# The causal mask of an attention block added by TensorE into PSUM, in place of a masked maximum on VectorE and a select on GpSimd

## The chip, the cores and the metric

One of the eight cores of one Trainium2 chip runs the kernel. The metric is the device time of one launch in microseconds. Five engines work side by side, each with its own queue, and wait for each other on semaphores: TensorE (matmuls and weight loads), VectorE, ScalarE, GpSimd, and SyncE, which here only issues DMAs. In the profile they are PE (and PEld for weight loads), DVE, ACT, POOL and SP.

## The reference

`x` is (4, 512, 512) float32: 4 batches, 512 positions, width 512, 16 heads of 32.

```
xn = layernorm(x)
q, k, v = split(xn @ w_qkv)            # 16 heads of 32
q, k = rope(rmsnorm(q) * q_gamma), rope(rmsnorm(k) * k_gamma)
scores = q @ k.T / sqrt(32)
scores = where(k_index <= q_index, scores, -1e30)      # the causal mask
s = (softmax(scores) @ v) @ w_out
g = silu(down(silu(gate(xn)) * up(xn)))     # int weights minus 128, times a scale per row
out = x + s * g
```

The kernel keeps float32 accuracy by splitting operands into a high and a low part and running matmuls on both parts in the format fp32r.

## The kernel before, in words

**Beats.** The work is written out by hand in beats. A beat `c` is one head of attention (64 beats, 0 to 63: 4 batches of 4 groups of 4 heads), and beside it the same beat prepares later heads: the projection of beat c+7 (`project`), the rms norm and rope of c+6 and c+5, the maxima of c+4. Each engine runs the same loop `beat(r, c)` from c = -8 to 64, and what it does in which order within a beat is the order of the code. `k = c % 4` is the head in its group. In 12 of each 16 beats (c from -3 to 8, 13 to 24, 29 to 40, 45 to 56) TensorE has one or two halves of the feed-forward layer as well (`gate_half`, eight matmuls of 512 columns each); below they are called gate beats. In the others (9 to 12, 25 to 28, 41 to 44) there are the transposes of the next batch instead. In c = 20 to 23, 36 to 39 and 52 to 55 `out_proj` adds twelve matmuls of 512 columns a beat. After beat 64 comes the down projection (`down`), TensorE alone for the most part.

**Scores, twice.** Softmax needs the row maximum before the exponential. `maxima` on TensorE computes scores with the queries on the partitions (line 1096: for the block of 128 queries `qb` only the (qb+1)*128 keys that can count) into the banks `X_PS`. VectorE takes the maximum of each head's row (line 857), with the mask added on the way: the triangle of 128 by 128 at the row's end, from `msk_w`. The maximum, negated, becomes an additional row of the queries. `scores_t` on TensorE then computes the scores a second time with the keys on the partitions (line 1060), in three operations `e`, which are matmuls of 512 columns; 384 and 128; and 256. ScalarE takes the exponential twice (`exps`: once as it is, `pf`, and once rounded to fp32r, `ph`), VectorE subtracts the two (`p_low`, giving `pl`), and GpSimd sets the masked triangle of both to zero (`keep_past`, line 534: `affine_select` of both 128 by 128 triangles in one instruction, one for each of the four blocks of keys). `p_v` on TensorE multiplies them with the values (line 1075); it waits for `tri_ok`, which `keep_past` raises.

**The bank of the projection.** `project` fills the one bank `QKV_PS`. It is free again when ScalarE has squared it, VectorE has summed the squares (`squares`, `ss`), GpSimd has taken the power -1/2 (`inv_rms`, `rr`, line 514) and VectorE has multiplied (`unit_rms`, `qn`, line 815). VectorE's `unit_rms` stands behind the maxima and the first `p_low` of its beat. GpSimd's `inv_rms` stands first in its beat, behind all that GpSimd had in the beat before: `keep_past` three times, `rope`, `out_sum` (line 542) at k = 1 and `norm` (line 547) at k = 3.

**The end of attention.** At beat 57 SyncE issues 22 loads of 256 KB for the down projection, behind a `gather` that waits for `out_sum`. The DMAs that bring the last group's maxima into the queries (`qst<-mrow`) stand behind these loads in the same queue.

Of the kernel before, what the change touches and what calls it, by code (L numbers as in the profile page):

```python
# [17 lines left out]
HD = H // NH  # L18
# [29 lines left out]
AT_CG, AT_QST, AT_MX = 128384 // 4, 145248 // 4, 194656 // 4  # L48
# [25 lines left out]
def build(nc, x, w_qkv, w_out, q_gamma, k_gamma, w_gu, s_gate, s_up, w_down, s_down,  # L74
          cos_tab, sin_tab, ident, mask_w, s_dram, rd_dram, wg_dram, hf_dram, out):
    top = ExitStack()
    with top:
# [36 lines left out]
        idr = sb("idr", [P, P], F32R)  # L114
        gam = sb("gam", [P, 2, HD])
# [24 lines left out]
        pp = sb("pp", [P, 2, sum(ST_W)], F32R)  # L140
        ph, pl = pp[:, 0], pp[:, 1]
# [5 lines left out]
        msk_w = sb("msk_w", [P, N], BF16)  # L147
# [43 lines left out]
        st_full, p_ok, pl_ok, tri_ok, pv_ok, o_ev = (sem(n) for n in ("st_full", "p_ok", "pl_ok", "tri_ok", "pv_ok", "o_ev"))  # L191
# [87 lines left out]
        def _(sp):  # L279
# [203 lines left out]
        def _(pool):  # L483
# [65 lines left out]
            def beat(r, c):  # L549
# [212 lines left out]
        def _(dve):  # L762
# [75 lines left out]
            def maxima(r, c, ops):  # L838

                qb, w = c % 4, (c % 4 + 1) * P  # L840
                for o in ops:
# [11 lines left out]
                    if qb == 0 and o == 0:  # L853
                        dve.wait_ge(c_in, 16 * 5)
# [462 lines left out]
```

## Time and profile before

| | |
|---|---|
| median of 3 runs | 759.63 us (758.81 to 768.27) |
| the profiled execution | 758.81 us, span 756.8 us |
| TensorE busy | 671.8 us, 89% |
| VectorE busy | 561.1 us, 74% |
| ScalarE busy | 447.9 us, 59% |
| GpSimd busy | 395.5 us, 52% |
| granted TensorE clock, mean | 0.961 |

The span is from the first to the last instruction; the 2.0 us around it belong to the launch. All times of trace rows count from the start of the span. A busy time of TensorE has the modelled end of each matmul in it, so that a matmul of 512 columns shows 0.40 us where the next one starts 0.23 us later; the pace of TensorE is read from the starts. The row shapes of matmuls are stationary rows*columns and moving rows x columns.

### The profile page before, as it was taken

What the parts mean: (1) busy time and instruction counts of PE and PEld (TensorE: products, weight loads), DVE (VectorE), ACT (ScalarE), POOL (GpSimd) and SP (SyncE); (2) the same over time, 40 slices, a digit from 0 to 9 for tenths busy, and PEclk for the clock granted to TensorE, in tenths of its full rate; (3) what the DMA queues carried; (4) which work ended last, traced back from release to release, by engine and by line L of the source; (5) the groups of instructions that cost most, each with busy time, mean ns of one, the idle gap of its engine ahead of it and who ended that gap; (6) DMA issues with size and microseconds to landing.
All of it is one profiled execution on the core that took longest, in us unless ns stands there. A gap on an engine that the chain in (4) does not pass through costs nothing.

```text
span 756.8 us, 12510 instructions
## 1 busy us (share of the span) xinstructions
PE 671.8 (89%) x3648; PEld 561.3 (74%) x3648; DVE 561.1 (74%) x1387; ACT 447.9 (59%) x1007; POOL 395.5 (52%) x594
## 2 busy tenths in 40 slices
PE   2479998888999999899999989999999835888996
PEld 2467887677888887778888877788888724666885
DVE  2577789889888778898887788887855856555473
ACT  2354766668676666776666577767665837533231
POOL 4433657588666656686665568856544624200000
PEclk9989999999999999999999999999999965699999
DMA  8134642522333332123343331143332181478662
GB/s 275 63 125 143 203 154 71 181 67 81 98 113 100 126 105 78 57 71 106 109 122 109 104 98 37 31 139 92 120 100 69 57 305 45 151 245 302 209 226 98
DMA packets 58994, 94.39 MB, mean 125 GB/s; under 512 B 12336, under 2 KB 15152, under 8 KB 58928
## 3 DMA queue, kind: packets, MB, share of 16 engines
q1 hardware_dynamic: 58928, 93.59, 38.7%
q8 instruction: 31, 0.51, 0.3%
q14 instruction: 35, 0.29, 0.1%
HBM read 59.09 MB, written 25.82 MB: 112 GB/s over the span
## 4 chain that ended last, share of the span: by engine, by line
PE 67%; POOL 8%; DVE 7%; issue 6%; DMA 5%; SPq 4%; ACT 2%; DVEq 0%; ACTq 0%; POOLq 0%
PE bank L1138 19%; PE bank L1035 16%; PE bank L1154 7%; PE bank L1075 7%; PE bank L1114 6%; PE bank L1096 5%; PE bank L1060 4%; PE bank L1047 3%; POOL rr L514 3%; POOL pp L534 2%; POOL rb L523 1%; SPq L343 1%; POOL ra L520 1%; DMA rd_dram<-rd 1%; DMA qst<-mrow 1%
## 5 line engine op out<-in xcount | busy, mean ns | idle before, releaser
L534 POOL TENSOR_SCALAR_AFFINE_SELECT pp<-pp 128x256 fp32r<-128x256 f32 x256 | 110.3, 443 | 170.1 <-DVE pp L835 169.6
L857 DVE CUSTOM_DVE_ANT_0 bank<-bank,msk_w 128x128 f32<-128x128 f32 (+3 forms) x256 | 121.4, 510 | 54.1 <-PE bank L1096 51.4
L637 ACT ACTIVATE pf<-bank 128x512 f32<-128x512 f32 (+1 forms) x192 | 100.8, 525 | 78.9 <-PE bank L1060 65.9
L835 DVE TENSOR_TENSOR pp<-pf,pp 128x512 fp32r<-128x512 f32 (+1 forms) x192 | 132.3, 690 | 14.1 <-ACT pp L638 13.8
L514 POOL TENSOR_TENSOR rr<-ss,half 128x8 f32<-128x8 f32 x64 | 108.4, 1694 | 45.9 <-DVE ss L803 45.9
L1075 PE MATMUL bank<-pp,va 128*65 128x512 f32 (+3 forms) x512 | 105.0, 325 | 12.5 <-POOL pp L534 8.4
L1138 PE MATMUL bank<-xnt_h,wgu 128*128 128x512 f32 x352 | 98.9, 402 | 3.7 <-DVE g L885 2.3
L638 ACT ACTIVATE pp<-bank 128x512 fp32r<-128x512 f32 (+1 forms) x192 | 100.9, 525 | 0.0
L1138 PE MATMUL bank<-xnt_l,wgu 128*128 128x512 f32 x352 | 96.4, 395 | 0.0
L1075 PEld LDWEIGHTS bank<-pp,va 128*65 128x65 f32 x512 | 60.9, 143 | 31.9 <-POOL pp L534 14.7
L1138 PEld LDWEIGHTS bank<-xnt_l,wgu 128*128 128x128 f32 x352 | 66.2, 188 | 16.3
L1060 PE MATMUL bank<-qst,kst 97*128 97x512 f32 (+3 forms) x256 | 66.0, 333 | 13.6 <-DMA qst<-mrow 13.6
L1035 PE MATMUL bank<-wq_h,xnt_h 128*128 128x384 f32 x256 | 59.2, 355 | 15.7 <-DVE qn L815 14.2
L1035 PE MATMUL bank<-wq_h,xnt_l 128*128 128x384 f32 x256 | 71.9, 365 | 0.0
L1154 PE MATMUL bank<-wd,ht_h 128*128 128x512 f32 x176 | 71.1, 404 | 0.9 <-DVE ht_l L907 0.9
L1096 PE MATMUL bank<-kst,qst 96*128 96x128 f32 (+3 forms) x256 | 70.6, 347 | 1.3 <-DVE mx L857 1.2
L1138 PEld LDWEIGHTS bank<-xnt_h,wgu 128*128 128x128 f32 x352 | 61.0, 189 | 13.9 <-issue 4.7
L1154 PE MATMUL bank<-wd,ht_l 128*128 128x512 f32 x176 | 70.6, 401 | 0.0
L1060 PEld LDWEIGHTS bank<-qst,kst 97*128 97x128 f32 x256 | 50.1, 200 | 26.0 <-DMA qst<-mrow 14.1
L523 POOL TENSOR_TENSOR rb<-qn,sg 128x128 f32<-128x128 f32 x128 | 67.6, 548 | 0.0
L1047 PEld LDWEIGHTS bank<-idr,tt 128*96 128x96 f32 x512 | 49.3, 127 | 19.5 <-DVE xnt_l L797 6.0
L626 ACT ACTIVATE kst<-bank 96x512 fp32r<-96x512 f32 x64 | 38.1, 595 | 41.2 <-PE bank L1047 40.4
(80 smaller groups left out, 1273.8 us busy)
## 6 DMA issues: line engine op xcount, KB each, us to landing
wgu<-wg_dram SPq DMA_DIRECT2D x66, 256.0 KB, 2.8
hf_dram<-g SPq DMA_DIRECT2D x44, 256.0 KB, 3.1
hf_raw<-hf_dram SPq DMA_DIRECT2D x44, 256.0 KB, 5.4
wg_dram<-wgu SPq DMA_DIRECT2D x22, 256.0 KB, 3.1
xr<-x SPq DMA_DIRECT2D x16, 256.0 KB, 4.1
stage<-w_gu SPq DMA_DIRECT2D x16, 256.0 KB, 3.4
oh<-oraw SPq DMA_DIRECT2D x64, 64.0 KB, 2.0
ol<-oraw SPq DMA_DIRECT2D x64, 64.0 KB, 2.0
```

Of the source, the lines that this page charges most:

```text
L514: pool.tensor_tensor(rr[:, s, :], ss[:, s, :], half[:], ALU.pow).then_inc(rr_ok, 1)
L534: op = pool.affine_select(pp[:, :, a:a + P], pp[:, :, a:a + P], [[0, 2], [1, P]], ALU.is_ge, 0.0, base=0, channel_multiplier=-1)
L637: act.activation(pf[:, tile], bank[:, 0:w], ACT.Exp, scale=SCALE)
L638: act.activation(ph[:, tile], bank[:, 0:w], ACT.Exp, scale=SCALE).then_inc(p_ok, 1)
L835: dve.tensor_tensor(pl[:, tile], pf[:, tile], ph[:, tile].bitcast(F32), ALU.subtract).then_inc(pl_ok, 1)
L857: op = dve.tensor_tensor_reduce(bank[:, a * w:(a + 1) * w], bank[:, a * w:(a + 1) * w], msk_w[:, N - w:N], 1.0, -3.0e38, ALU.add, ALU.max, ...
L1035: op = pe.matmul(QKV_PS[:, 0:3 * GC], x_[:, k, t * P:(t + 1) * P], w_[:, k, cols], start=(a == 0), stop=(a == len(todo) - 1))
L1060: op = pe.matmul(bank[:, c0:c0 + w], kst[0:KS + 1, par, h, j * P:(j + 1) * P], qst[0:KS + 1, par, h, j * P:N], start=True, stop=True)
L1075: op = pe.matmul(PV_PS[0:VW, j * P:N], va[:, v, j, h, :], part[:, a:a + w], start=(j == 0 and part is ph), stop=(j == 2 and part is pl))
L1096: op = pe.matmul(bank[:, a * w:(a + 1) * w], qst[0:KS, par, h, qb * P:(qb + 1) * P], kst[0:KS, par, h, 0:w], start=True, stop=True)
L1138: op = pe.matmul(GU_PS[:], wgu[:, s, k, :], x_[:, k, :], start=(a == 0), stop=(a == len(todo) - 1))
L1154: op = pe.matmul(DN_PS[t][:], h_[:, m, t * P:(t + 1) * P], wd[:, m, :], start=(m == 0 and h_ is ht_h[b % 2]), stop=(m == MT - 1 and h_ is ...
```

## The change

The mask is added to the scores in PSUM by a further matmul. Behind each of the 256 matmuls of `maxima` and the 256 of `scores_t` stands one of a stationary identity in bfloat16 (`idb`, 128 by 128) and a moving triangle in bfloat16 of zeros and -1e30 (`msk_s` with queries on the partitions, `msk_t` with keys on them), 128 columns, accumulating onto the triangle's 128 columns. VectorE then takes plain maxima, one `tensor_reduce` for all the heads of an operation, and `keep_past` is gone. `p_v` waits for `pl_ok` (VectorE's `p_low`) directly. `norm` on GpSimd stands one beat earlier. `ph` and `pl` are two tiles, and some addresses move by 768 bytes.

```diff
-                             (gam[:, 1, :], k_gamma.to_broadcast([P, HD])), (msk_w[:], mask_w)):
+                             (gam[:, 1, :], k_gamma.to_broadcast([P, HD])), (idb[:], ident_b),
+                             (msk_s[:], mask_s), (msk_t[:], mask_t)):
                 sp.dma_start(dst, src).then_inc(c_in, 16)
...
-            def keep_past(j, e):
-
-                pool.wait_ge(pl_ok, NOP * j + e + 1)
-                for _, c0, _ in ST_OPS[e]:
-                    a = ST_AT[e] + c0
-                    op = pool.affine_select(pp[:, :, a:a + P], pp[:, :, a:a + P], [[0, 2], [1, P]], ALU.is_ge, 0.0,
-                                            base=0, channel_multiplier=-1)
-                op.then_inc(tri_ok, 1)
...
-                if k == 3 and there(4 * r + (c - 7) // 4, B * G):
-                    norm(4 * r + (c - 7) // 4)
-                if there(j, NB):
-                    keep_past(j, 2)
+                if k == 2 and there(4 * r + (c - 6) // 4, B * G):
+                    norm(4 * r + (c - 6) // 4)
...
-                    for a, h in enumerate(heads):
-                        col = h * TB + qb
-                        op = dve.tensor_tensor_reduce(
-                            bank[:, a * w:(a + 1) * w], bank[:, a * w:(a + 1) * w], msk_w[:, N - w:N], 1.0, -3.0e38,
-                            ALU.add, ALU.max, mx[:, col:col + 1])
-                    op.then_inc(sm_ok, 1)
+                    h0 = heads[0]
+                    dve.tensor_reduce(mx[:].rearrange("p (h t) -> p h t", t=TB)[:, h0:h0 + len(heads), qb],
+                                      bank[:, 0:len(heads) * w].rearrange(
+                                          "p (h n) -> p h n", n=w), AX.X, ALU.max).then_inc(sm_ok, 1)
...
-                    op = pe.matmul(bank[:, c0:c0 + w], kst[0:KS + 1, par, h, j * P:(j + 1) * P],
-                                   qst[0:KS + 1, par, h, j * P:N], start=True, stop=True)
+                    pe.matmul(bank[:, c0:c0 + w], kst[0:KS + 1, par, h, j * P:(j + 1) * P],
+                              qst[0:KS + 1, par, h, j * P:N], start=True, stop=False)
+                    op = pe.matmul(bank[:, c0:c0 + P], idb[:], msk_t[:], start=False, stop=True)
...
-                pe.wait_ge(tri_ok, NOP * j_ + e + 1)
+                pe.wait_ge(pl_ok, NOP * j_ + e + 1)
...
-                        op = pe.matmul(bank[:, a * w:(a + 1) * w], qst[0:KS, par, h, qb * P:(qb + 1) * P],
-                                       kst[0:KS, par, h, 0:w], start=True, stop=True)
+                        pe.matmul(bank[:, a * w:(a + 1) * w], qst[0:KS, par, h, qb * P:(qb + 1) * P],
+                                  kst[0:KS, par, h, 0:w], start=True, stop=False)
+                        op = pe.matmul(bank[:, (a + 1) * w - P:(a + 1) * w], idb[:], msk_s[:], start=False, stop=True)
```

TensorE at the opening of a gate beat with k = 1, before: the second half of the scores' matmuls, the first maxima, and the values' product. Names are output, moving and stationary operand, and the shape is output partitions by columns.

```order
L1060 MATMUL bank<-qst,kst 128x512
L1060 MATMUL bank<-qst,kst 128x384
L1060 MATMUL bank<-qst,kst 128x128
L1096 MATMUL bank<-kst,qst 128x256 x2
L1075 MATMUL bank<-pp,va 65x384 x2
```

The same place in the changed kernel (its line 1044 is the scores' matmul, 1081 the maxima's, 1060 the values'):

```order
L1044 MATMUL bank<-qst,kst 128x512
L1046 MATMUL bank<-msk_t,idb 128x128
L1044 MATMUL bank<-qst,kst 128x384
L1046 MATMUL bank<-msk_t,idb 128x128
L1044 MATMUL bank<-qst,kst 128x128
L1046 MATMUL bank<-msk_t,idb 128x128
L1081 MATMUL bank<-kst,qst 128x256
L1083 MATMUL bank<-msk_s,idb 128x128
L1081 MATMUL bank<-kst,qst 128x256
L1083 MATMUL bank<-msk_s,idb 128x128
```

Every matmul of scores or maxima now has a matmul of 128 columns with its own weights (`idb`) behind it: five more here, eight in the beat.

GpSimd in a beat with k = 3 in which the next batch is prepared, before, up to the `rr` of the beat behind it:

```order
L534 AFFINE_SELECT pp<-pp 128x2x128
L520 TENSOR_TENSOR ra<-qn,cg 128x256
L523 TENSOR_TENSOR rb<-qn,sg 128x8x16 x2
L534 AFFINE_SELECT pp<-pp 128x2x128 x2
L510 TENSOR_TENSOR rstd<-ve,half 128x1
L547 TENSOR_TENSOR on<-on,rdb 128x512
L534 AFFINE_SELECT pp<-pp 128x2x128
L514 TENSOR_TENSOR rr<-ss,half 128x8
```

GpSimd in the changed kernel, from `out_sum` (its line 536) at k = 1 over the beat with k = 2 to the `rr` (517) of the beat with k = 3:

```order
L536 TENSOR_TENSOR on<-oh,ol 128x512
L517 TENSOR_TENSOR rr<-ss,half 128x8
L523 TENSOR_TENSOR ra<-qn,cg 128x256
L526 TENSOR_TENSOR rb<-qn,sg 128x8x16 x2
L513 TENSOR_TENSOR rstd<-ve,half 128x1
L541 TENSOR_TENSOR on<-on,rdb 128x512
L517 TENSOR_TENSOR rr<-ss,half 128x8
```

The selects are gone from the queue, and `norm` (541) now stands ahead of the `rr` of k = 3, where it stood ahead of that of k = 0.

## Rows read from the trace of the kernel before

**Rows 1.** the page, part 1 (busy time) and part 4 (the chain).

```profile
PE 671.8 (89%) x3648; PEld 561.3 (74%) x3648; DVE 561.1 (74%) x1387; ACT 447.9 (59%) x1007; POOL 395.5 (52%) x594
...
PE 67%; POOL 8%; DVE 7%; issue 6%; DMA 5%; SPq 4%; ACT 2%; DVEq 0%; ACTq 0%; POOLq 0%
```

**Rows 2.** stages: window, length, busy (count) of PE PEld DVE ACT POOL, clock, DMA.

```profile
72.73:124.05 51.32, 51.29 (x301) 44.02 (x300) 43.02 (x125) 34.77 (x80) 30.29 (x48) 1.00 0.48 160
124.05:156.08 32.03, 26.90 (x151) 22.08 (x150) 29.54 (x77) 19.44 (x48) 22.56 (x31) 1.00 0.43 133
156.08:185.71 29.63, 25.20 (x164) 20.98 (x163) 25.83 (x68) 22.91 (x55) 23.35 (x33) 1.00 0.29 82
185.71:282.34 96.63, 96.63 (x553) 82.31 (x552) 77.37 (x203) 64.74 (x151) 59.50 (x90) 1.00 0.35 104
282.34:302.85 20.51, 19.53 (x111) 16.39 (x110) 17.30 (x46) 13.22 (x31) 13.67 (x19) 1.00 0.29 82
...
575.88:596.01 20.13, 19.36 (x111) 16.29 (x110) 14.31 (x39) 13.07 (x31) 12.11 (x18) 1.00 0.15 46
596.01:627.18 31.17, 13.09 (x67) 9.51 (x65) 18.26 (x45) 14.40 (x31) 10.48 (x18) 0.70 0.61 216
627.18:650.53 23.35, 16.02 (x54) 11.41 (x55) 19.31 (x30) 18.18 (x38) 11.95 (x18) 0.50 0.14 35
650.53:756.80 106.27, 95.94 (x401) 76.71 (x400) 53.75 (x85) 32.85 (x56) 2.57 (x2) 0.97 0.63 214
```

**Rows 3.** TensorE in order of time, around 360 us: start, us, what.

```profile
355.98 0.42 PE L1047 MATMUL bank<-idr,tt 128*96 128x128 f32 x4
356.24 0.59 PE L1035 MATMUL bank<-wq_h,xnt_l 128*128 128x384 f32 x2
...
359.96 0.63 PE L1060 MATMUL bank<-qst,kst 97*128 97x512 f32 x3
360.43 0.61 PE L1096 MATMUL bank<-kst,qst 96*128 96x128 f32 x4
360.87 0.87 PE L1075 MATMUL bank<-pp,va 128*65 128x384 f32 x6
```

**Rows 4.** groups by line, shapes apart: busy us, mean ns, idle before.

```profile
L534 POOL TENSOR_SCALAR_AFFINE_SELECT pp<-pp 128x256 fp32r<-128x256 f32 x256 | 110.3, 443 | 170.1 <-DVE pp L835 169.6
...
L857 DVE CUSTOM_DVE_ANT_0 bank<-bank,msk_w 128x512 f32<-128x512 f32 x64 | 43.6, 703 | 11.4 <-PE bank L1096 11.4
...
L857 DVE DVE_READ_ACCUMULATOR2_ANT mx<- 128x1 f32 x256 | 35.9, 140 | 0.0
...
L803 DVE TENSOR_REDUCE ss<-sq 128x8 f32<-128x264 f32 x64 | 26.9, 420 | 12.8 <-ACT sq L601 12.3
```

**Rows 5.** waits of TensorE: us in total, times, longest.

```profile
PE bank L1035 <- DVE qn L815: 14.2, 14, 1.8
PE bank L1060 <- DMA qst<-mrow: 13.6, 1, 13.6
```

**Rows 6.** VectorE and then TensorE around 306 us, in order of time.

```profile
306.29 0.42 DVE L815 TENSOR_TENSOR qn<-bank,rr 128x256 f32<-128x256 f32 x1
...
306.85 0.94 PE L1035 MATMUL bank<-wq_h,xnt_h 128*128 128x384 f32 x4 [1.08 <-DVE qn L815]
```

**Rows 7.** GpSimd, SyncE and TensorE from 600 to 628 us.

```profile
601.71 1.44 POOL L542 TENSOR_TENSOR on<-oh,ol 128x512 f32<-128x512 f32 x1
...
606.90 0.34 SPq L340 DMA_DIRECT2D wd_raw<-w_down  x1
...
627.18 1.22 PE L1060 MATMUL bank<-qst,kst 97*128 97x512 f32 x3 [13.57 <-DMA qst<-mrow]
```

**Rows 8.** GpSimd and TensorE at the last head's end.

```profile
647.74 1.44 POOL L547 TENSOR_TENSOR on<-on,rdb 128x512 f32<-128x512 f32 x1
...
650.05 0.69 PE L1075 MATMUL bank<-pp,va 128*65 128x256 f32 x2 [1.11 <-POOL pp L534]
```

**Rows 9.** SyncE's queue in the first microseconds.

```profile
4.98 0.43 SPq L290 DMA_DIRECT2D msk_w<-mask_w  x1
```

More of the change, by code:

```diff
@@ L47 @@
 RING = 4
-AT_CG, AT_QST, AT_MX = 128384 // 4, 145248 // 4, 194656 // 4
+AT_CG, AT_QST, AT_MX = 129152 // 4, 146016 // 4, 195424 // 4
 HELD_B = AT_CG - 65536 // 4 - MT * N
@@ L74, in build @@
 def build(nc, x, w_qkv, w_out, q_gamma, k_gamma, w_gu, s_gate, s_up, w_down, s_down,
-          cos_tab, sin_tab, ident, mask_w, s_dram, rd_dram, wg_dram, hf_dram, out):
+          cos_tab, sin_tab, ident, ident_b, mask_s, mask_t, s_dram, rd_dram, wg_dram, hf_dram, out):
     top = ExitStack()
@@ L114, in build @@
         idr = sb("idr", [P, P], F32R)
+        idb = sb("idb", [P, P], BF16)
+        msk_s = sb("msk_s", [P, P], BF16)
+        msk_t = sb("msk_t", [P, P], BF16)
         gam = sb("gam", [P, 2, HD])
@@ L139, in build @@
         pf = sb("pf", [P, sum(ST_W)])
-        pp = sb("pp", [P, 2, sum(ST_W)], F32R)
-        ph, pl = pp[:, 0], pp[:, 1]
+        ph = sb("ph", [P, sum(ST_W)], F32R)
+        pl = sb("pl", [P, sum(ST_W)], F32R)
         wgu = sb("wgu", [P, RING, KT, P], F32R)
@@ L146, in build @@
         sdb = sb("sdb", [P, H])
-        msk_w = sb("msk_w", [P, N], BF16)
         pa.close()
@@ L190, in build @@
         m0_in = sem("m0_in")
-        st_full, p_ok, pl_ok, tri_ok, pv_ok, o_ev = (sem(n) for n in ("st_full", "p_ok", "pl_ok", "tri_ok", "pv_ok", "o_ev"))
+        st_full, p_ok, pl_ok, pv_ok, o_ev = (sem(n) for n in ("st_full", "p_ok", "pl_ok", "pv_ok", "o_ev"))
         og_in, d_in, rd_ok, rd_out, rb_in = (sem(n) for n in ("og_in", "d_in", "rd_ok", "rd_out", "rb_in"))
@@ L491, in tables @@
             def tables():
-                pool.wait_ge(c_in, 16 * 5)
+                pool.wait_ge(c_in, 16 * 7)
                 for a in range(2):
@@ L552, in beat @@
                     inv_rms(j + 6, (c + 6) % 2)
-                if there(j, NB):
-                    keep_past(j, 0)
                 if there(j + 6, NB):
                     rope(j + 6, (c + 6) % 2, (c + 6) % 4)
-                if there(j, NB):
-                    keep_past(j, 1)
                 b, t = ln_at(r, c)
@@ L565, in beat @@
                     out_sum(4 * r + (c - 5) // 4)
-                if k == 3 and there(4 * r + (c - 7) // 4, B * G):
-                    norm(4 * r + (c - 7) // 4)
-                if there(j, NB):
-                    keep_past(j, 2)
+                if k == 2 and there(4 * r + (c - 6) // 4, B * G):
+                    norm(4 * r + (c - 6) // 4)
             run_beats(pool, beat)
@@ L1162, in beat @@
                 if isinstance(r, int) and r == 0 and c == -4:
-                    pe.wait_ge(c_in, 16 * 5)
+                    pe.wait_ge(c_in, 16 * 7)
                     pe.wait_ge(ones_ok, 4)
@@ L1300 @@
         "ident": np.eye(P, dtype=np.float32),
-        "mask_w": np.concatenate([np.zeros((P, N - P)), np.where(tri[None, :] > tri[:, None], NEG, 0.0)],
-                                 1).astype(ml_dtypes.bfloat16),
+        "ident_b": np.eye(P, dtype=np.float32).astype(ml_dtypes.bfloat16),
+        "mask_s": np.where(tri[None, :] > tri[:, None], NEG, 0.0).astype(ml_dtypes.bfloat16),
+        "mask_t": np.where(tri[:, None] > tri[None, :], NEG, 0.0).astype(ml_dtypes.bfloat16),
     }
@@ L1312 @@
     build(nc, d["x"], d["w_qkv"], d["w_out"], d["q_gamma"], d["k_gamma"], d["w_gu"], d["s_gate"],
-          d["s_up"], d["w_down"], d["s_down"], d["cos_tab"], d["sin_tab"], d["ident"],
-          d["mask_w"], s_dram, rd_dram, wg_dram, hf_dram, out)
+          d["s_up"], d["w_down"], d["s_down"], d["cos_tab"], d["sin_tab"], d["ident"], d["ident_b"],
+          d["mask_s"], d["mask_t"], s_dram, rd_dram, wg_dram, hf_dram, out)
     r = run_bass_kernel_spmd(nc, [arrays], core_ids=[0])
```

2 lines of the change are left out of this document (removed).

## Prediction

> **What bounds the kernel now.** I read the page first: TensorE is busy 671.8 us of 756.8 and has 67% of the chain that ended last, GpSimd 8% and VectorE 7% [rows 1]. That would make TensorE the bound, but a mean over stages hides where. So I cut the span at the beats (the start of each head's scores) and read the busy time of each stage [rows 2]. Three kinds show. Beats 0 to 5 and 13 to 22 (the latter stage twice more, at 332 and 479 us) have TensorE busy for their whole length: 51.29 of 51.32 us, 96.63 of 96.63. These are 36 beats in which nothing but TensorE's own queue counts. Beats 9 to 12 (and twice more) have TensorE busy 25.20 of 29.63 us, and beats 6 to 8 have it at 26.90 of 32.03 with VectorE at 29.54. Then comes the end of attention, beats 57 to 63, where TensorE is idle for more than a third of the time and the granted clock is 0.70 and then 0.50 (1.2 GHz of 2.4). The down projection behind that has no masks. Third, the waits: where TensorE waits before beat 57, it is mostly for `qn`, so for the bank of the projection, 14.2 us in 14 waits [rows 5]; it hardly waits for `keep_past`.
>
> **What a mask matmul costs TensorE.** No row has a bfloat16 matmul, so the price is bounded by fp32r ones of the same 128 columns. Ends are modelled, so I take starts [rows 3]. The four matmuls of the maxima for qb = 0 (128 columns, weights 128 wide) start at 360.43 and the next group at 360.87: 0.44 us, 0.11 each. The four of the line 1047 (128 columns too, but weights 96 wide) go from 355.98 to 356.24: 0.065 each. The moving side is the same in both; what differs is the width of the weights loaded for the next one. So a matmul of 128 columns costs 0.11 us when 128-wide weights must come in behind it, and 0.065 when narrower ones do. A mask matmul always covers the load of the real matmul behind it. In the new order, over four beats, 27 of the 32 masks stand ahead of 128-wide weights and 5 ahead of narrower ones (`va`, 65 wide, or `tt`): 27 x 0.11 + 5 x 0.065 = 3.30 us. Seven old matmuls of 128 columns (the last of `scores_t` operation 1, four times, and three of qb = 0) had 128-wide weights behind them and now have `idb`: if the load of `idb` is quick they give back 7 x 0.045 = 0.32, if it is like the others nothing. So 2.98 to 3.30 us over four beats; I take 0.79 us a beat. The row nearest to the case is that with 128-wide weights, which is why the range is not centred on the cheap row.
>
> The bounds outside: at 0.065 for each, 0.52 us a beat. If a change of number format kept both loads from being hidden, 0.22 for each, 1.76 a beat. Neither has a row of its own kind.
>
> The Trainium skill (TensorE: Matmul & The Clock Gate, LDWEIGHTS) has the load time as columns over 1.2 in ns, 107 ns at 128 columns and 80 at 96. The first agrees with the 0.11 us of rows 3, the second is above the 0.065 there. The same page (Weight-path perf modes) says that weights of 128 columns that are not FP32 load faster; by that rule the give-back of 0.32 us would be had, and the sum below would be 1 to 2 us lower. It speaks against this change all the same, since the slow load is the next, real one.
>
> **The sum, stage by stage.**
> - The 36 beats in which TensorE is busy throughout: 36 x 0.79 = +28.4 us (27 to 30). Nothing covers it: idle time there is nil [rows 2].
> - Beats -4 to -1 have only the maxima's masks, four each: +1.6.
> - Beats 6 to 8: TensorE gets 2.4 us more and has 5.1 idle. VectorE, which is nearly full there, loses the accumulator reads, 35.9 us over 64 beats or 0.56 a beat [rows 4], while its maxima become a reduce; scaled from the reduce of 264 elements at 0.42 us, one of 512 is an estimated 0.68, against 0.70 for the old instruction without its read. At best all idle time goes (26.90 + 2.4 - 32.03 = -2.7), at worst none (+2.4). I take -1, near VectorE's saving of 3 x 0.56.
> - Beats 9 to 12, three times: between 25.20 + 3.2 - 29.63 = -1.3 and +3.2 each. I take 0. The reason is in one wait: at 306.85 TensorE goes on 0.15 us after the `qn` that began at 306.29 [rows 6]. That `qn` stands in VectorE's queue behind a maximum and a `p_low`, which follow from scores and transposes that TensorE makes at the beat's start; one or a few masks come ahead of them (+0.1 to +0.4), VectorE's part gets shorter by about as much, and the other masks fit into the idle 1.1 us. In two of the four beats GpSimd's `out_sum` and `norm` come ahead of `rr`; without the selects they end earlier, which gains where `rr` is late and is lost where `p_low` ends last.
> - Beats 23 and 24, 39 and 40, 55 and 56: 1.0, 1.0 and 0.8 us idle against 1.6 more work. +0.6 to +1.6, taken at +1.0 each: +3.0.
> - Beats 57 to 59: TensorE waits 13.57 us until 627.18 for a DMA that stands behind the 22 loads [rows 5, 7]. Its own masks there are hidden by that wait. What counts is when the loads are issued, 606.90, and SyncE issues them behind a `gather` that waits for `out_sum`, which GpSimd begins at 601.71 directly behind selects. Three selects of 0.44 us [rows 4] stand ahead of `out_sum` in that beat: -1.3.
> - Beats 60 to 63: four scores' masks a beat at the half clock, against selects that lie between `p_low` and `p_v`. The last `p_v` waits 1.11 us for the select at 650.05, which itself stood behind `norm` (647.74) [rows 8]; there the norm has moved a beat ahead. I take -3 over the four beats (0 to -4.5).
> - The head: two more DMA issues of 0.43 us on SyncE [rows 9] and fewer bytes: +0.2 (0 to 0.9).
> - GpSimd loses 110.3 us of selects [rows 4] and VectorE some 40. In the 36 full beats both are off the path, so this is worth nothing there. `norm` a beat earlier may wait for `rdb` for a microsecond; the `rr` behind it has that much slack.
>
> 28.4 + 1.6 - 1 + 0 + 3.0 - 1.3 - 3 + 0.2 = +27.9 us. On the profiled execution, 758.81 us (span 756.8 and 2.0 around it), that is 786.7. The median of the runs shown lies 0.8 above that execution: 787 us, 3.6% above 759.63.
>
> **The rivals.**
> - *The waits are given back in full.* GpSimd and VectorE let the bank loop run so fast that TensorE uses all its idle time: -1.7 more in beats 6 to 8, -3.9 in the three stages 9 to 12, -1.2 in the pairs. 787 - 7 = 780; with the modelled ends in front of each wait counted as idle too, as low as 775. For it: 170.1 us of GpSimd's idle time are spent in front of selects [rows 4]. Against it: the `qn` of rows 6. The Trainium skill (GPSIMD Engine Reference, Specifications) has GpSimd and VectorE sharing their ports to SBUF, so that VectorE with two SBUF inputs would run faster without the selects; this case would be its result.
> - *Cheap masks.* bfloat16 makes loads and matmuls quick and each mask costs 0.065. Then 36 x 0.52 = 18.7 in place of 28.4, and about 3 less in the other stages: 774.
> - *Not slower.* Both at once, by one mechanism: TensorE's order is so loosely bound that a mask is streamed in time that it would wait anyway. The idle time from 72.73 to 596.01 is the 5.1, three times 4.4, twice 1.0 and 0.8 of the stages above, 21 us. 472 masks before beat 57 at 0.065 are 31 us; less 21 and less the 4.3 of the end, that leaves +6: 765 us, which is no measurable change. It decides from a price under 0.086 us a mask ((15 + 21 + 4.3) / 472), with all idle time used. Against it: the 36 full beats have no idle time to stream in.
> - *Dear masks.* A change between fp32r and bfloat16 costs extra. At 0.16 us a mask: 1.28 a beat, 50 us in all, 809; at 0.22, 840.
>
> **How the numbers follow.** My forecast has 0.65 (780 to 793). The waits given back have 0.10 (775 to 781), cheap masks 0.09 (772 to 777), not slower 0.06, dear masks 0.10 (above 800). A measurement of this kernel can tell about 2%, that is 774.8. Slower by more than that: 0.65 + 0.10 + 0.10 less what of it lies under 774.8, plus a part of cheap masks, 0.85. Within 2%: 0.13. Faster: 0.02. The range runs from the cheap masks to the upper bound of the unknown stages (27.9 + 2 in the full beats + 3.4 and 9.6 if no wait shrinks, at 802), cut at 800: 773 to 800.
>
> **What would show it.** In the changed profile: the full stages of 96.63 us are longer by 10 x 0.79, so 104.5, and TensorE is still busy throughout; the four pairs of qb = 0 take 0.70 to 0.88 us from the first start to the next group where they took 0.44; the four beats with transposes keep 29.6 within 1.5 us; the selects' rows are gone and GpSimd's busy time is near 285; the wait for the DMA behind the loads stays at 9 to 13 us. The forecast is wrong if mask matmuls follow each other closer than 0.07 us, if full beats show gaps in front of masks, or if the beats with transposes shorten by more than 2 us in four.

## The result, and the profile after

The changed kernel takes **791.92 us** (median of 4 runs, 791.6 to 792.94); the kernel before, run beside it, 761.19 us. The ratio is 1.039, with a 95% interval of 1.0318 to 1.0462: slower. Forecast were 787 us and a range of 773 to 800.

Parts 1 and 4 of the page of the changed kernel's profiled execution (793.75 us, span 791.8) answer to [rows 1].

```profile
PE 716.0 (90%) x4160; PEld 575.5 (73%) x4160; DVE 530.2 (67%) x1051; ACT 450.1 (57%) x1007; POOL 293.0 (37%) x338
...
PE 68%; DMA 7%; issue 7%; DVE 6%; POOL 6%; SPq 4%; ACT 2%; DVEq 0%; POOLq 0%; ACTq 0%
```

GpSimd lost 102 us of work (to 293, where 285 was forecast) and VectorE 31, and TensorE, which sets the time, gained 44 in 512 more matmuls. The same stages as in [rows 2], cut at the same beats (window, length, busy time of PE, PEld, DVE, ACT and POOL, clock, DMA share, GB/s):

```profile
70.73:126.61 55.88, 55.88 (x350) 45.87 (x348) 40.86 (x92) 34.89 (x80) 20.87 (x26) 1.00 0.43 147
126.61:157.97 31.36, 28.59 (x176) 22.70 (x174) 27.15 (x61) 19.42 (x48) 17.39 (x18) 1.00 0.45 136
157.97:188.51 30.54, 27.40 (x196) 22.20 (x194) 25.71 (x48) 23.21 (x55) 17.21 (x18) 1.00 0.27 79
188.51:293.42 104.91, 104.91 (x634) 84.89 (x632) 72.84 (x148) 64.98 (x151) 44.02 (x49) 1.00 0.32 96
293.42:315.05 21.63, 20.86 (x128) 16.82 (x126) 16.44 (x36) 13.37 (x31) 10.04 (x11) 1.00 0.27 77
...
628.63:662.05 33.42, 13.42 (x91) 8.89 (x89) 17.53 (x31) 14.35 (x31) 4.94 (x6) 0.79 0.62 201
662.05:685.67 23.62, 19.04 (x72) 12.99 (x73) 16.75 (x31) 18.52 (x39) 2.80 (x2) 0.50 0.13 35
```

A ten-beat stage went from 96.63 to 104.91 us and TensorE is still busy throughout. Against the terms of the prediction:

| part | forecast, us | profile, us |
|---|---|---|
| 36 full beats | +28.4 | +29.5 |
| beats -4 to -1 and head | +1.8 | -2.0 |
| beats 6 to 8 | -1 | -0.7 |
| beats 9 to 12 and the two like them | 0 | +0.9, +0.9, +0.3 |
| the three pairs of beats | +3.0 | +3.7 |
| beats 57 to 59 | -1.3 | +2.3 |
| beat 60 to the end | -3 | +0.2 |
| sum | +27.9 | +35.1 |

The sum is that of two profiled executions, of which the one of before was 2.4 us under the median of the runs beside it and the one of after 1.8 over its own; the medians differ by 30.7.

TensorE in order of time at the maxima of qb = 0, where [rows 3] have four matmuls in 0.44 us:

```profile
376.27 0.31 PE L1081 MATMUL bank<-kst,qst 96*128 96x128 f32 x1
376.41 0.23 PE L1083 MATMUL bank<-msk_s,idb 128*128 128x128 bf16 x1
376.46 0.31 PE L1081 MATMUL bank<-kst,qst 96*128 96x128 f32 x1
...
376.98 0.23 PE L1083 MATMUL bank<-msk_s,idb 128*128 128x128 bf16 x1
377.02 0.37 PE L1060 MATMUL bank<-ph,va 128*65 128x384 f32 x1
```

Four pairs take 0.75 us. The rhythm is uneven: 0.14 from the real matmul to its mask, 0.05 from the mask to the next real one; the first experiment comes back to it. Of TensorE's waits, against [rows 5]:

```profile
PE bank L1044 <- DMA qst<-mrow: 16.1, 1, 16.1
...
PE bank L1019 <- DVE qn L803: 9.8, 15, 1.8
```

The wait behind the loads was forecast at 9 to 13 us and is 16.1.

### The profile page after: what moved, and what is told of

It reads as the page before. It is cut to its first block, busy times and chain, and to the rows that moved or that the text cites. A ratio compares the mean times of both kernels' runs of the same rounds, so it can differ in the third digit from the quotient of the medians.

```text
span 791.8 us, 12942 instructions
## 1 busy us (share of the span) xinstructions
PE 716.0 (90%) x4160; PEld 575.5 (73%) x4160; DVE 530.2 (67%) x1051; ACT 450.1 (57%) x1007; POOL 293.0 (37%) x338
## 4 chain that ended last, share of the span: by engine, by line
PE 68%; DMA 7%; issue 7%; DVE 6%; POOL 6%; SPq 4%; ACT 2%; DVEq 0%; POOLq 0%; ACTq 0%
PE bank L1124 18%; PE bank L1019 14%; PE bank L1060 7%; PE bank L1140 6%; PE bank L1100 6%; PE bank L1081 5%; PE bank L1044 4%; PE bank L1031 3%; POOL rr L517 2%; PE bank L1046 2%; DMA rd_dram<-rd 2%; PE bank L1083 2%; POOL rb L526 2%; DMA rdb<-rd_dram 1%; SPq L346 1%
## 5 line engine op out<-in xcount | busy, mean ns | idle before, releaser
L517 POOL TENSOR_TENSOR rr<-ss,half 128x8 f32<-128x8 f32 x64 | 106.1, 1658 | 161.8 <-DVE ss L791 161.8
L842 DVE TENSOR_REDUCE mx<-bank 128x1 f32<-128x384 f32 (+3 forms) x176 | 109.6, 637 | 83.9 <-PE bank L1083 83.1
L823 DVE TENSOR_TENSOR pl<-pf,ph 128x512 fp32r<-128x512 f32 (+1 forms) x192 | 124.6, 649 | 19.0 <-ACT ph L626 18.8
L523 POOL TENSOR_TENSOR ra<-qn,cg 128x256 f32<-128x256 f32 x64 | 58.2, 909 | 118.5 <-DVE qn L803 118.5
L626 ACT ACTIVATE ph<-bank 128x512 fp32r<-128x512 f32 (+1 forms) x192 | 100.9, 525 | 0.0
L1044 PE MATMUL bank<-qst,kst 97*128 97x512 f32 (+3 forms) x256 | 83.0, 377 | 16.1 <-DMA qst<-mrow 16.1
L1081 PE MATMUL bank<-kst,qst 96*128 96x128 f32 (+3 forms) x256 | 83.5, 377 | 1.3 <-DVE mx L842 1.3
L1060 PE MATMUL bank<-ph,va 128*65 128x512 f32 (+3 forms) x256 | 77.7, 328 | 5.0 <-ACT oraw L634 3.1
L1060 PE MATMUL bank<-pl,va 128*65 128x512 f32 (+3 forms) x256 | 72.7, 320 | 0.0
L1031 PE MATMUL bank<-idr,tt 128*96 128x128 f32 x512 | 55.4, 231 | 5.9 <-DVE xnt_l L785 3.5
```

The costliest lines, as they stand in the source:

```text
L517: pool.tensor_tensor(rr[:, s, :], ss[:, s, :], half[:], ALU.pow).then_inc(rr_ok, 1)
L626: act.activation(ph[:, tile], bank[:, 0:w], ACT.Exp, scale=SCALE).then_inc(p_ok, 1)
L823: dve.tensor_tensor(pl[:, tile], pf[:, tile], ph[:, tile].bitcast(F32), ALU.subtract).then_inc(pl_ok, 1)
L842: dve.tensor_reduce(mx[:].rearrange("p (h t) -> p h t", t=TB)[:, h0:h0 + len(heads), qb], bank[:, 0:len(heads) * w].rearrange("p (h n) -> ...
L1044: pe.matmul(bank[:, c0:c0 + w], kst[0:KS + 1, par, h, j * P:(j + 1) * P], qst[0:KS + 1, par, h, j * P:N], start=True, stop=False)
L1060: op = pe.matmul(PV_PS[0:VW, j * P:N], va[:, v, j, h, :], part[:, a:a + w], start=(j == 0 and part is ph), stop=(j == 2 and part is pl))
```

## The experiments

The theory to be tested: a mask matmul costs TensorE about 0.10 us since its 128 columns are over before the next 128-wide fp32r weights are in. The rivals: the price belongs to the columns, to the change of format, or to a wait that the rest of the change moved. Lines of code are those of each kernel; "stage" is beats 13 to 22.

### Rows of matmuls behind the last projection

```diff
+ for _ in range(24):
+     pe.matmul(bank[:, 0:512], R[:, 0:P], Q[:, 0:512], start=True, stop=False)
+     pe.matmul(bank[:, 0:128], idb[:], msk_t[:], start=False, stop=True)
+ ... the same with a mask of 64 columns, with an fp32r mask (idr), with 64-wide weights
```

> The changed kernel with rows of matmuls added behind its last projection, on banks and tiles that nobody else uses there; the output is unchanged. Each row is 24 times a pair (a real fp32r matmul of 512, 384, 256 or 128 columns with weights 128 wide, then a mask) or 48 times a single matmul. Theory (weight load): a mask of 128 columns is too short for the next 128-wide fp32r weights to come in behind it, so a pair of 512 + mask takes 0.233 + 0.11 = 0.34 us, the same 0.34 with a mask of 64 columns, the same with an fp32r mask in place of the bfloat16 one and the same with mask weights 64 wide; with real weights 64 wide it falls to 0.29 to 0.30. Pairs of 384 and 256: 0.28 and 0.23; 128 + mask 0.17 to 0.22; one merged mask of 512 columns behind four of 128 takes 4 x 0.11 + 0.23 = 0.67, less than the 0.76 of four pairs. Rival 1 (streaming): the mask costs its own columns, 0.06, and something of the accumulation; then 64 columns are 0.03 cheaper than 128. Rival 2 (format switch): bfloat16 after fp32r costs extra; then the fp32r mask is cheaper than the bfloat16 one by 0.03 or more.

Windows of three rows of 24 pairs each: 512 + bfloat16 mask, the same with a 64-column mask, 512 + fp32r mask.

```profile
787.79:796.34 8.55, 8.55 (x49) 4.82 (x48) 0.00 (x0) 0.00 (x0) 0.00 (x0) 1.00 0.00 0
796.34:804.98 8.64, 8.64 (x50) 4.98 (x50) 0.00 (x0) 0.00 (x0) 0.00 (x0) 1.00 0.01 2
804.98:813.34 8.36, 8.36 (x51) 7.32 (x50) 0.00 (x0) 0.00 (x0) 0.00 (x0) 1.00 0.00 0
```

Divided by 24: 0.356, 0.360 and 0.348 us. Half the columns save nothing, which rejects the price by columns; the fp32r mask is cheaper by only 0.008, under the 0.03 that the format rival asked for. A 512 alone took 0.229, so a mask costs 0.12 to 0.13.

The starts leave one more rival. The 128-wide load for the next real matmul starts together with the mask (both at 795.94), the real matmul is recorded at 795.98 and the next mask at 796.30. So the lost time shows behind the start of the real matmul, and it could also be the mask's own load, which starts only with the mask. The fp32r masks speak against that: their load starts 0.23 us ahead of them (805.41, the mask at 805.64), behind the real matmul's start, and they cost 0.12 all the same.

The expectation missed two rows. With mask weights 64 wide the pair took 0.60 at the full clock, not 0.34:

```profile
813.34 0.45 PE L1252 MATMUL bank<-ht_h 96*128 96x512 f32 x1
813.71 0.11 PEld L1255 LDWEIGHTS bank<-msk_t,idb 128*64 128x64 bf16 x1 [0.24 <-issue]
813.71 0.24 PE L1255 MATMUL bank<-msk_t,idb 128*64 128x128 bf16 x1
813.88 0.19 PEld L1252 LDWEIGHTS bank<-ht_h 96*128 96x128 f32 x1
813.88 0.49 PE L1252 MATMUL bank<-ht_h 96*128 96x512 f32 x1
```

The 64-wide load doesn't start until the matmul ahead has gone through (0.37 us after its start), and the next 128-wide load starts with its matmul: neither is hidden. Within this row the clock fell to 0.50, where the pair took 0.97. The second miss is the row behind it, with real weights 64 wide as well: expected at 0.29 to 0.30 at the full clock, its pair took 0.86 at a clock of 0.50, and the mask's load again waited until the matmul ahead had gone through:

```profile
834.04 0.69 PE L1252 MATMUL bank<-ht_h 96*64 96x512 f32 x1
834.66 0.13 PEld L1255 LDWEIGHTS bank<-msk_t,idb 128*64 128x64 bf16 x1 [0.44 <-issue]
```

The rows behind it, also at the half clock, are repeated in the next kernel.

### The same at the full clock

```diff
+ rows of 384, 256, 128 + mask; 256, 128, mask alone; 4 x 128 + one mask of 512;
+ 512 + mask + mask; 512 with 65-wide weights + mask
```

> In the first kernel with rows of matmuls added behind the last projection the granted clock fell to 0.50 in the middle of them, in the row with masks of 64-wide weights. This kernel repeats the rest in shorter rows without that one. Theory, at the full clock: a mask behind a real matmul of 384, 256 or 128 columns costs about 0.12, 0.12 and 0.075 more than the real one alone (pairs of 0.30, 0.24 and 0.185); a mask alone, behind another mask, 0.073; 512 + two masks 0.43, so the second mask costs 0.07 and not 0.12; with real weights 65 wide the pair of 512 + mask takes 0.30 in place of 0.356. Rival (the price belongs to each mask, not to what is loaded behind it): the second mask costs 0.12 too and the pair with 65-wide weights takes 0.356.

Windows in order of time, from a row of 512 alone on; what each holds is named below them. Divide by 16, 12, 12, 12, 12, 16, 16, 6, 10 and 11:

```profile
782.63:786.30 3.67, 3.67 (x17) 3.00 (x16) 3.27 (x5) 0.63 (x1) 0.00 (x0) 1.00 0.16 64
786.30:789.82 3.52, 3.52 (x26) 2.32 (x24) 0.00 (x0) 0.00 (x0) 0.00 (x0) 1.00 0.21 82
789.82:792.77 2.95, 2.95 (x26) 2.49 (x26) 0.00 (x0) 0.00 (x0) 0.00 (x0) 1.00 0.00 0
792.77:794.29 1.52, 1.52 (x14) 1.52 (x14) 0.00 (x0) 0.00 (x0) 0.00 (x0) 1.00 0.00 0
794.29:796.45 2.16, 2.16 (x26) 2.16 (x25) 0.00 (x0) 0.00 (x0) 0.00 (x0) 1.00 0.00 0
796.45:798.27 1.82, 1.82 (x19) 1.82 (x18) 0.00 (x0) 0.00 (x0) 0.00 (x0) 1.00 0.03 9
798.27:799.15 0.88, 0.88 (x18) 0.88 (x18) 0.00 (x0) 0.00 (x0) 0.00 (x0) 1.00 0.00 0
799.15:802.82 3.67, 3.67 (x34) 3.54 (x32) 0.00 (x0) 0.00 (x0) 0.00 (x0) 1.00 0.00 0
803.35:807.48 4.13, 4.13 (x34) 2.63 (x32) 0.00 (x0) 0.00 (x0) 0.00 (x0) 1.00 0.00 0
807.89:811.28 3.39, 3.39 (x25) 1.72 (x24) 0.00 (x0) 0.00 (x0) 0.00 (x0) 1.00 0.00 0
```

That is 0.229; 384 + mask 0.293; 256 + mask 0.246; 256 alone 0.127; 128 + mask 0.180; 128 alone 0.114; mask alone 0.055; 4 x 128 + one mask 0.61 (four pairs would be 0.72); 512 + two masks 0.413; 512 with narrower weights + mask 0.308. The second mask costs 0.057 where the first costs 0.127, and the pair is 0.048 cheaper with 65-wide weights behind the mask. The same mask has two prices, and what differs is the load behind it: the theory holds. (The 65-wide pair has no row of its real matmul alone; against the 0.229 of the 128-wide one, its mask costs 0.079.) A mask behind 128 columns costs 0.066, since those 128 columns were too short for a wide fp32r load and are not for `idb`.

### One half of the change at a time

```diff
# scores only: changed kernel, with before's matmul and before's instruction for the maxima
- pe.matmul(<the triangle of the bank>, idb[:], msk_s[:], start=False, stop=True)
- dve.tensor_reduce(mx[...], bank[...], AX.X, ALU.max)
+ op = dve.tensor_tensor_reduce(bank[...], bank[...], msk_w[:, N - w:N], 1.0, -3.0e38, ALU.add, ALU.max, mx[...])
# maxima only: kernel before, with idb and msk_s, one mask behind each maxima matmul,
# and the reduce on VectorE; selects and norm stay
```

> Only the scores are masked on TensorE; the maxima keep the mask and maximum in one VectorE instruction as before. Four of the eight masks a beat are left. Theory (each mask costs TensorE about 0.10 us, nothing hides it in full beats): the full stage of ten beats takes 96.6 + 4.1 = 100.8 us and the whole some 16 us more than before, 777 (774 to 780). Rival (the cost comes from a changed wait, not from the masks as such): the stage stays near 96.6 or goes all the way to 104.9, depending on which half holds the wait.

> The other half: only the maxima are masked on TensorE, with the reduce on VectorE; the selects stay on GpSimd, norm at its old place. Theory: full stage 96.6 + 4.1 = 100.8 us, whole 775 (772 to 780): half of what the full change costs, since the two halves add up. Rival (VectorE's relief gives the waits back): the stages with transposes get shorter than 29.6 by over 1 us each and the whole stays under 770.

Scores only: 778.18 us, ratio 1.0207 (1.0155 to 1.0258). Maxima only: 773.74, ratio 1.0150 (1.0105 to 1.0195). This row is the stage of the scores-only kernel:

```profile
189.64:291.51 101.87, 101.10 (x593) 83.14 (x592) 74.55 (x201) 65.07 (x151) 44.36 (x49) 1.00 0.32 98
```

and this the same of maxima only:

```profile
186.56:286.97 100.41, 100.41 (x594) 84.12 (x592) 75.36 (x152) 64.76 (x151) 59.49 (x90) 1.00 0.33 101
```

Both wholes are where the theory had them. Maxima only is also right in its stage (+3.8 for 40 masks, 0.094 each); its stage with transposes came out at 29.29, 0.34 shorter than before, not by over 1. Scores only has 1.1 us too much in the stage, and TensorE idle for 0.8 of it. Something other than masks is in there.

### No masks at all

```diff
- pe.matmul(..., start=True, stop=False)
- op = pe.matmul(bank[...], idb[:], msk_t[:], start=False, stop=True)
+ op = pe.matmul(..., start=True, stop=True)      # scores and maxima alike: nothing is masked
```

> The changed kernel with its mask matmuls left out altogether, and no other masking in their place, so the causal mask is not applied: GpSimd and VectorE have their relief and TensorE pays nothing. Theory: full stages return to 96.6 us, since TensorE's queue alone bounds them; what the relief is worth shows in the other stages, about 1 us each, and at the end of attention: 752 to 758 against 761 before. Rival (the relief is worth much, by freed ports or shorter waits, and the masks cost more than 0.8 us a beat to eat it up): under 745, with full stages shorter than 96.

756.08 us, ratio 0.9919 (0.9884 to 0.9954): the relief of GpSimd and VectorE is worth 0.8%, clear of the noise but small, and the masks cost the 36 us up to 792. But the full stage is longer than before, not equal:

```profile
182.90:280.68 97.78, 96.71 (x553) 82.33 (x552) 72.09 (x149) 64.66 (x151) 44.13 (x49) 1.00 0.34 103
...
187.59 1.30 POOL L536 TENSOR_TENSOR on<-oh,ol 128x512 f32<-128x512 f32 x1
187.60 1.84 DVE L823 TENSOR_TENSOR pl<-pf,ph 128x512 fp32r<-128x512 f32 x1
...
189.52 0.62 DVE L864 SCALAR_TENSOR_TENSOR g<-g,bank 128x512 f32<-128x512 f32 x1
190.29 0.47 PE L1122 MATMUL bank<-xnt_h,wgu 128*128 128x512 f32 x1 [0.79 <-DVE g L864]
```

In beat 13 `out_sum` (L536) no longer stands behind a select, starts earlier and meets a `p_low` of 512 columns (L823), which lasts 1.84 us in place of about 0.68. The gate's product (L864) follows late, and TensorE waits 0.79 us for its bank. Before, `out_sum` met the `p_low` of 256 columns behind it, where nobody waited.

### The norm back in its place

```diff
- if k == 2 and there(4 * r + (c - 6) // 4, B * G):
-     norm(4 * r + (c - 6) // 4)
+ if k == 3 and there(4 * r + (c - 7) // 4, B * G):
+     norm(4 * r + (c - 7) // 4)
```

> The changed kernel with norm back at its old place on GpSimd (k = 3). In the changed kernel's trace the norm of the beats with transposes waits for rdb and then runs beside VectorE's t_low at the front of the next beat, which takes 1.51 us there in place of 0.43, and that beat is 1.05 us longer than before. Theory (collision on SBUF between GpSimd's norm and a VectorE instruction with two SBUF operands): the four beats with transposes return from 30.5 to 29.5 (29.2 to 29.9) us in the first two of their three places, full stages stay at 104.9, the whole is 2 to 3 us less than the changed kernel, 787 to 790. Rival (the excess of those beats is the masks'): they stay at 30.5.

791.62 us (790.36 to 793.02), ratio 1.0400 (1.0347 to 1.0454): no change in the whole, above the 787 to 790 expected. The part that was in question did as the theory had it. In the changed kernel norm (L541) and VectorE's `t_low` (L817) meet at the front of beat 11:

```profile
173.42 1.28 POOL L541 TENSOR_TENSOR on<-on,rdb 128x512 f32<-128x512 f32 x1 [2.47 <-DMA rdb<-rd_dram]
173.47 1.51 DVE L817 TENSOR_TENSOR tt<-qp,tt 128x256 fp32r<-128x256 f32 x1 [0.35 <-ACT tt L602]
```

With norm back, the three stages with transposes take 29.75, 29.46 and 29.49 us in place of 30.54, 30.51 and 29.94. Most of that gain was lost to the same thing elsewhere. Beats 15 and 19 became 0.28 and 0.24 us longer, for norm now meets their `p_low`; the full stage is 105.4.

```profile
211.91 1.29 POOL L541 TENSOR_TENSOR on<-on,rdb 128x512 f32<-128x512 f32 x1
211.97 0.69 DVE L842 TENSOR_REDUCE mx<-bank 128x1 f32<-128x512 f32 x1 [0.35 <-PE bank L1083]
212.58 1.17 DVE L823 TENSOR_TENSOR pl<-pf,ph 128x512 fp32r<-128x512 f32 x1
```

The reduce between the two, with its one operand in PSUM, keeps its 0.69 us beside the same norm.

### GpSimd's order in time as before

```diff
+ pool.wait_ge(pl_ok, NOP * j + 1)     # each where a select stood; norm at k == 3
  rope(j + 6, (c + 6) % 2, (c + 6) % 4)
+ pool.wait_ge(pl_ok, NOP * j + 2)
  ... out_sum, norm ...
+ pool.wait_ge(pl_ok, NOP * j + 3)
```

> The changed kernel with GpSimd's order in time as before, without the selects: norm at its old place, and a wait for p_low where each of the three selects stood. In the run without masks the full stage took 97.8 us against 96.6 before, and there out_sum of the first beat runs beside a p_low of 512 columns, which takes 1.84 us. Theory: with the waits out_sum runs later, behind that p_low; the full stage loses the collision, most of which the masks had covered: 104.9 becomes 104.4 to 104.6; the beats with transposes 29.3 to 29.7; the whole 786 to 789. What is left above the 761 before is then the price of the masks alone. Rival (selects off GpSimd only ever help): full stages stay at 104.9 or grow, and the whole stays at 792 or above.

790.79 us (789.85 to 791.66), ratio 1.0389 (1.0337 to 1.0441); the whole is 1.8 us over the expected range, the stages with transposes are right (29.80, 29.50, 29.51), and the full stage is just over its range:

```profile
188.80:293.48 104.68, 104.68 (x633) 85.09 (x632) 71.59 (x150) 64.85 (x151) 42.29 (x48) 1.00 0.32 97
```

So 8.05 of the stage's 8.28 us are the masks themselves, 0.101 each, and the collision adds 0.2, since the masks in beat 13 ran in time that TensorE would have waited.

### One mask for each bank

```diff
  for a, h in enumerate(SM_OPS[qb][o]):
-     pe.matmul(..., start=True, stop=False)
-     op = pe.matmul(bank[:, (a + 1) * w - P:(a + 1) * w], idb[:], msk_s[:], start=False, stop=True)
+     pe.matmul(..., start=(a == 0), stop=False)
+ op = pe.matmul(<the hs triangles of the bank>, idb[:], msk_s[:] broadcast hs times, start=False, stop=True)
# likewise one mask for the two triangles of the scores' operation 1
```

> The changed kernel with one mask matmul for each bank in place of one for each triangle: 512 columns for the four heads of qb = 0, 256 for the two of qb = 1 and for operation 1 of the scores. 32 masks in four beats become 23, with the same columns streamed. In the rows added behind the changed kernel, four pairs of 128 took 4 x 0.185 and four reals with one merged mask 0.62. Theory (the price is the next weights' load, not the columns): some 0.6 to 0.7 us less in four beats, the full stage 104.9 becomes 103.2 (102.9 to 103.6), the whole 783 (781 to 786). Rival (the price is the columns that are streamed): nothing changes, 104.9 and 792.

780.46 us (779.36 to 782.22), ratio 1.0252 (1.0189 to 1.0315); full stage:

```profile
186.38:289.71 103.33, 103.09 (x611) 83.61 (x610) 72.79 (x148) 65.02 (x151) 44.06 (x49) 1.00 0.32 98
```

The same columns in fewer matmuls save 1.6 us in ten beats and 11 us in all, somewhat more than the 6 to 11 expected. The price goes with the number of matmuls more than with their columns.

### Every mask twice

```diff
+ pe.matmul(bank[...], idb[:], msk_t[:], start=False, stop=False)
  op = pe.matmul(bank[...], idb[:], msk_t[:], start=False, stop=True)
```

> The changed kernel with each mask matmul issued twice (the masked entries get the large negative number twice, which changes nothing else). Theory (a mask costs 0.10 to 0.12 because a 128-wide fp32r load comes behind it; a mask in front of a mask costs its own 0.073): 0.58 a beat more, full stage 104.9 + 5.8 = 110.7 (110.2 to 111.2), whole 818 (814 to 822). Rival (each mask costs the same): as much again as the first eight did, full stage 112.0 to 113.2, whole above 822.

812.01 us (811.41 to 812.75), ratio 1.0656 (1.064 to 1.0672); full stage:

```profile
192.30:301.66 109.36, 109.36 (x713) 89.75 (x712) 71.84 (x148) 64.99 (x151) 44.59 (x49) 1.00 0.32 93
```

The second eighty masks cost 4.45 us, 0.056 each, against 0.101 for the first. Both expectations are missed, the theory's by its number: 0.073 came from the first rows, where part of that row ran at the half clock; the rows at the full clock have 0.055, which the stage repeats. The rival, equal prices, is out by far.

### The wait behind the loads

The wait of [rows 7] (13.57 us) is the largest that TensorE has. Two kernels take it up, both without masks on TensorE.

```diff
  if c == LOAD_AT:
-     for m in range(MT): load_wd(m); load_hf(0, m)
+     for m in range(4): load_wd(m); load_hf(0, m)
+ if c == LOAD_AT + 2:                    # behind m0_out and m_out
+     for m in range(4, MT): load_wd(m); load_hf(0, m)
```

> The kernel before, with no mask on TensorE, and one other thing: of the 22 loads that SyncE issues in beat 57, only the first 8 stay there; the other 14 come in beat 59 behind the transfers of the row maxima, for which TensorE waits 13.6 us at the start of beat 60. Theory (that wait is queueing behind the loads): it falls to 2 to 6 us and the whole to 748 to 754 against 761. Rival (the loads are needed as early as they are): the wait moves to VectorE's and ScalarE's work on them and to the down projection, and the whole stays within 3 us of 761.

> The kernel before with the loads split 10 and 12 in place of 8 and 14 (the fifth pair stays in beat 57). In the split at 8, ScalarE waited 5.2 us for a load of hf_raw that had moved behind, and TensorE 3.2 us for ScalarE. Theory: that wait shrinks by some 3 us and the transfer of the maxima lands 1 to 2 us later: 751 to 755. Rival (the loads' landing sets the end of attention whichever way they are cut): the same 755 as the split at 8.

Split at 8 loads: 755.32 us, ratio 0.9920 (0.9886 to 0.9954), 1.3 us above the expected range; TensorE's wait is 5.9 us and beats 57 to 59 take 23.57 in place of 31.17. Split at 10: 753.41 us, ratio 0.9886 (0.9866 to 0.9907), in its range; there the row is

```profile
PE bank L1064 <- DMA qst<-mrow: 6.6, 1, 6.6
```

ScalarE's longest wait for a load is 5.3 us against 5.2, where the theory had it shrink by some 3, and the two intervals overlap: which split is better stays open. Both beat the kernel before, clear of the noise but by about 1% only. In both profiles the first stage with transposes, far ahead of the loads, took 31.1 us at a clock of 0.95 where the kernel before has 29.63 at 1.00. Up to beat 57 their order is that of the kernel before, so this is no effect of the split.

### All that helped, with masks

```diff
+ one mask for each bank, GpSimd's three waits, loads split 10 and 12
```

> The changed kernel with all that helped: one mask matmul for each bank, GpSimd's old order in time by waits, and the loads split 10 and 12. Theory (the gains add up): 780.5 less 2 to 3 less 6 to 8: 771 (768 to 774), full stage 103.2; above the 761 of before all the same, since 0.66 us a beat of masks stay on TensorE. Rival (the wait for the maxima's transfer was cover for the masks in the beats around it): 776 or more.

772.30 us (770.37 to 774.22), ratio 1.0127 (1.0098 to 1.0156), as the theory said; the full stage is 102.69, half a microsecond under it. TensorE is busy throughout in it, and 6.1 us of masks remain in each full stage. Mended, the masked form is still 1.3% slower than the kernel before, and 19 us slower than that kernel with the same loads split.

## Why the prediction was right, and where its steps missed

**The bound and the price: right.** TensorE's queue alone counts in the full beats, and 84% of the extra time (29.5 of 35.1 us) came from there, against +28.4 in the forecast. The price of 0.11 was read from four matmuls of 128 columns in [rows 3]; the added rows have 0.12 behind a long matmul, 0.066 behind one of 128, 0.079 ahead of narrower weights. With 20, 7 and 5 of them in four beats (the prediction's counts) that is 3.25 us, 0.81 a beat; the prediction took 0.79 and the kernel with GpSimd's order kept shows 0.80. The full stages were forecast at 104.5 and are 104.9, the four pairs at 0.70 to 0.88 us and are 0.75. The give-back for `idb`, which the prediction left between 0 and 0.32 us, is had in full (0.066 against 0.114). The Trainium skill (TensorE: Matmul & The Clock Gate, Weight-path perf modes) says that weights of 128 columns load faster when they are not FP32; the 0.055 of a mask alone beside the 0.114 of the fp32r matmul of the same size agrees.

That the whole came so near to 787 us is in part luck: the head came out 3.8 us under its term, and beats 9 to 12, beats 57 to 59 and the part from beat 60 on came out 8.9 us over theirs.

**The four rivals: out.** The prices of 0.065 and 0.16 are settled by the rows; a mask costs 0.065 or less only behind another short matmul. The waits were not given back in full: even without masks beats 6 to 8 lost 1.5 us and the stages with transposes 0.2 to 0.4 each. One reading of the waits was too rough. TensorE waited for `keep_past` ten times before beat 57, for 3.8 us in all, against 11.3 for `qn`; the 14.2 of [rows 5] is for the whole kernel.

**Beats 9 to 12 at nothing: missed by +2.1.** The step was that earlier work on GpSimd "gains where `rr` is late and is lost where `p_low` ends last". It left out that GpSimd and VectorE slow each other. Norm a beat earlier waited 2.47 us for `rdb`, where the prediction had one, and then met `t_low` on the path; with norm back, each of the three stages is within 0.2 us of before, so the masks themselves did fit into the idle time. In the two kernels with added rows the three stages are 1.3 and 1.5 us over before in sum, so some of the 2.1 is chance. The prediction held the shared ports for a gain once the selects are gone; the runs show that what counts is which pair of instructions meets, and the selects had kept the two long additions beside work that nobody waited for. The Trainium skill (SBUF — State Buffer, Who interferes with whom) says that a VectorE instruction with two SBUF inputs contends with a GpSimd instruction that reads SBUF, and that the order of issue decides which of the two is held up. The rows agree: 1.84 us is 0.68 of work and most of `out_sum`'s 1.30. Who is held up can turn with a small shift of the starts: without masks, norm (168.87) and `t_low` (168.88) met in beat 11 too, and there `t_low` kept 0.42 us while norm took 1.58 in place of 1.28.

**Beats 57 to 59 at -1.3: missed, +2.3.** The first half of the step came true in part: `out_sum` began 5.17 us into the stage in place of 5.70, so 0.5 us earlier and not 1.3. What followed did not. SyncE's queue and then TensorE in the changed kernel:

```profile
636.35 0.58 SPq L368 DMA_DIRECT2D rd_dram<-rd  x1
639.55 0.60 SPq L376 DMA_DIRECT2D rdb<-rd_dram  x1
640.33 0.34 SPq L343 DMA_DIRECT2D wd_raw<-w_down  x1
...
652.47 0.64 SPq L382 DMA_DIRECT2D qst<-mrow  x1
...
662.05 0.80 PE L1044 MATMUL bank<-qst,kst 97*128 97x512 f32 x1 [16.09 <-DMA qst<-mrow]
```

The reciprocals' way to DRAM took 3.2 us (1.7 before), so the loads were issued 11.7 us into the stage, not 10.9: 0.8 us of the 2.3. The other 1.4 lie in the transfers. From the first load's issue to the matmul that waits for the maxima it took 21.7 us (640.33 to 662.05), and 20.3 before (606.90 to 627.18). It is not the chance of one execution: the two kernels with rows added at the end are the changed kernel up to there, and they have 2.8 and 2.9 us for the reciprocals and 32.8 and 33.1 for the stage. The kernels with norm or waits back have 2.8 too; eight others, with masks and without, have 1.7, and with every mask twice the stage took 31.5. So it is not the number of masks. Why the transfers are slow in some kernels was not settled.

**Beats 60 on at -3, the head at +1.8: both missed.** From beat 60 the profile has +0.2. Without masks beats 60 to 62 took 14.43 us, with them 16.27, before 15.75: the gain from the selects was there (-1.3), and the scores' masks at the half clock took 1.8. The prediction had named both and weighed only the first. In the two kernels with added rows beats 60 to 62 took 15.9, so 0.4 of that is chance. The head is 2.0 us shorter. The same head is in three profiles of either kind: 71.1 to 72.7 us for the kernel before and the two with split loads, 69.8 to 70.7 for the changed kernel and the two with added rows. So it is shorter by 1.6 us on average. The 1.6 us of the maxima's masks were hidden in idle time; what made it shorter stays open.

**The pairs at +3.0:** +3.7, right in kind, near the upper end.

## What to carry to other kernels

An extra short matmul is not priced by its columns. Ask what is loaded behind it: on this TensorE it cost 0.12 us ahead of 128-wide fp32r weights and 0.06 ahead of `idb`, so put such matmuls together and make one out of several. Work moved off an engine that isn't the bound gives little back by itself (0.8% here), and it can remove waits that had kept long GpSimd instructions clear of VectorE's: look at which pairs of instructions meet afterwards. The cheapest gain here was in neither, but in the order of a DMA queue: small transfers that an engine waits for go ahead of bulk loads.

## What the runs showed of the hardware

- TensorE, starts of like matmuls in a row at clock 1.00, fp32r, 96 rows: 512 columns 0.229 us, 256 0.127, 128 0.114 with 128-wide weights and 0.062 with 65-wide ones (16 of them); bfloat16 128 columns with 128-wide weights 0.055.
- A bfloat16 mask with 64-wide weights between 128-wide matmuls made the pair 0.60 us instead of 0.356; neither load was hidden. With 65-wide fp32r weights nothing of the kind was seen (0.308). The Trainium skill (TensorEngine Tiling (Array Packing), Key Properties) says that a change of the tiling mode drains the engine. That would fit this row, but the row with both weights 64 wide has no change between 64 and 128 columns, and its loads were not hidden either (0.86 at a clock of 0.50); the cause stays open.
- The granted clock was 1.00 until 813 us in that kernel, through 31 us of pairs without a gap, fell in the row with gaps in front of each 64-wide load, stood at 0.50 up to the masks alone, and was back at 1.00 behind them. The shorter rows of the second kernel kept 1.00 throughout.
- VectorE's instructions with two SBUF operands took up to 1.84 us beside a GpSimd addition of 128x512, against 0.68; a reduce of PSUM kept its 0.69.
